# Feed-forward with double-width gelus and 16-bit integers, and another order at the end of the cross attention

## The diff under test

In the first pass the gelu takes one row block of two halves, 1,024 columns, at once; TensorE forms the four products of such a pair one behind the other, into four pairs of PSUM banks, `xTq` has four buffers, and a maximum goes over one such pair. In the second pass ScalarE's rounding writes 16-bit integers over the values, VectorE copies these into bf16, and the normalisation is shared two blocks to two in every part. In the cross attention the sums are inverted, and the inverses stored, earlier within a group's step, and the output projection of half 6 goes ahead of a part of the last half's.

```diff
@@ cross attention, SyncE, TensorE, VectorE @@
                     m = i * NG + g
+                    if g == 1 and half(i - 1) and i - 1 != LAST:
+                        store_inv(i - 1)
...
                     if g == 1 and half(i - 1) and i - 1 != LAST:
-                        store_inv(i - 1)
                         load_g_u(i - 1)
...
                             if m - 2 == OWN:
+                                for a in range(2):
+                                    project_out("o_g", LAST - 1, a)
                                 project_last(OWN)
...
-                        if g == 1 and half(i - 2) and i - 2 != LAST:
+                        if g == 1 and half(i - 2) and i - 2 < LAST - 1:
                             project_out("o_g", i - 2, x)
...
                         if g == 1:
+                            if x == 0 and half(i - 1) and i - 1 != LAST:
+                                invert_sums(i - 1)
                             if half(i - 2):
                                 add_residual("g", i - 2, x)
-                            if x == 0 and half(i - 1) and i - 1 != LAST:
-                                invert_sums(i - 1)
...
@@ feed-forward, tiles @@
-        hmax = m.sb("hmax", [P, N * HH + 1])
+        hmax = m.sb("hmax", [P, N * HC])
...
-        xTq = m.sb("xTq", [P, 2, KC, TH], BF16)
+        xTq = m.sb("xTq", [P, 4, KC, TH], BF16)
...
+        PAIRS = 4
+        pair_ps = ps[:, :, :].rearrange("p (h y) t -> p h y t", y=2)
...
+        def values_and_integers(n, a):
+
+            part = h_all[:, n, a * HH:(a + 1) * HH, :].rearrange("p (x a) t -> p x (a t)", x=2)
+            return part, part.bitcast(I16)[:, :, 0:HH * TH // 2]
...
@@ TensorE @@
-            for n in range(N):
-                pe.wait_ge(x_q, n + 1)
+            for d in range(N // 2):
                 for h in range(HC):
-                    need(pe, gelu_done, (n - 1) * HC + h + 1)
-                    for c in range(KC):
-                        mm = pe.matmul(ps[:, h, :], w1q[:, c, h * P:(h + 1) * P], xTq[:, n % 2, c, :],
-                                       start=(c == 0), stop=(c == KC - 1))
-                    mm.then_inc(mm1, 1)
-            pe.wait_ge(gelu_done, N * HC)
+                    need(pe, gelu_done, d * HC + h + 1 - PAIRS)
+                    for y in range(2):
+                        if h == 0:
+                            pe.wait_ge(x_q, 2 * d + y + 1)
+                        for c in range(KC):
+                            mm = pe.matmul(pair_ps[:, h % PAIRS, y, :], w1q[:, c, h * P:(h + 1) * P],
+                                           xTq[:, (2 * d + y) % 4, c, :], start=(c == 0), stop=(c == KC - 1))
+                        mm.then_inc(mm1[y], 1)
...
@@ ScalarE @@
-            for n in range(N):
+            for d in range(N // 2):
                 for h in range(HC):
-                    act.wait_ge(mm1, n * HC + h + 1)
-                    nc.scalar.activation(h_all[:, n, h, :], ps[:, h, :], ACT.Gelu,
+                    for y in range(2):
+                        act.wait_ge(mm1[y], d * HC + h + 1)
+                    nc.scalar.activation(h_all[:, 2 * d:2 * d + 2, h, :], pair_ps[:, h % PAIRS], ACT.Gelu,
                                          bias=b1s[:, h:h + 1], scale=s1[:, 0:1]).then_inc(gelu_done, 1)
 
             def round_h(n, a):
-                part = h_all[:, n, a * HH:(a + 1) * HH, :].rearrange("p a t -> p (a t)")
-                nc.scalar.activation(part, part, ACT.Identity, bias=magic[:, 0:1],
-                                     scale=inv[:, 1:2]).then_inc(h_round, 1)
+                part, as_int = values_and_integers(n, a)
+                nc.scalar.activation(as_int, part, ACT.Copy, scale=inv[:, 1:2]).then_inc(h_round, 1)
...
-                for k in ((0, 1), (2,))[a]:
+                for k in (2 * a,):
...
@@ GpSimd @@
-                pool.wait_ge(mm1, (n - 1) * HC)
+                need(pool, mm1[n % 2], (n // 2 - 1) * HC)
                 pool.wait_ge(x_round, n + 1)
-                nc.gpsimd.tensor_scalar(xTq[:, n % 2], xT[:, n % 2], MAGIC, None, ALU.subtract).then_inc(x_q, 1)
+                nc.gpsimd.tensor_scalar(xTq[:, n % 4], xT[:, n % 2], MAGIC, None, ALU.subtract).then_inc(x_q, 1)
...
@@ VectorE @@
-            for n in range(N):
-                for a in range(HC // 2):
-                    split = 2 if n == N - 1 and a == HC // 2 - 1 else 1
-                    for x in range(split):
-                        first, last = 2 * a + x, 2 * a + 2 - (split - 1 - x)
-                        dve.wait_ge(gelu_done, n * HC + last)
-                        nc.vector.tensor_reduce(hmax[:, n * HH + a + x:n * HH + a + x + 1],
-                                                h_all[:, n, first:last, :].rearrange("p a t -> p (a t)"), AX_X,
-                                                ALU.max, apply_absolute_value=True).then_inc(hmax_done, 1)
-            dve.wait_ge(hmax_done, N * HC // 2 + 1)
+            for d in range(N // 2):
+                for h in range(HC):
+                    dve.wait_ge(gelu_done, d * HC + h + 1)
+                    at = 2 * (d * HC + h)
+                    nc.vector.tensor_reduce(hmax[:, at:at + 2], h_all[:, 2 * d:2 * d + 2, h, :], AX_X, ALU.max,
+                                            apply_absolute_value=True).then_inc(hmax_done, 1)
+            dve.wait_ge(hmax_done, N * HC // 2)
...
-                nc.vector.tensor_scalar(hq[:, n % 2, a * HH:(a + 1) * HH, :].rearrange("p a t -> p (a t)"),
-                                        h_all[:, n, a * HH:(a + 1) * HH, :].rearrange("p a t -> p (a t)"),
-                                        MAGIC, None, ALU.subtract).then_inc(h_q, 1)
+                nc.vector.tensor_copy(hq[:, n % 2, a * HH:(a + 1) * HH, :].rearrange("p (x a) t -> p x (a t)", x=2),
+                                      values_and_integers(n, a)[1]).then_inc(h_q, 1)
...
-            def normalise_last(n):
-                dve.wait_ge(shift_done, 2 * n + 2)
-                part = residual[:, HALVES[n], NT - 1, :]
-                nc.vector.tensor_scalar(part, part, ln[:, n % 2, 2, NT - 1:NT], ln[:, n % 2, 3, NT - 1:NT], ALU.mult,
+            def normalise_odd(n, a):
+                dve.wait_ge(shift_done, 2 * n + a + 1)
+                k = 2 * a + 1
+                part = residual[:, HALVES[n], k, :]
+                nc.vector.tensor_scalar(part, part, ln[:, n % 2, 2, k:k + 1], ln[:, n % 2, 3, k:k + 1], ALU.mult,
                                         ALU.add).then_inc(norm_own, 1)
...
-            first = h_all[:, 0, 0:HH, :].rearrange("p a t -> p (a t)")
-            nc.vector.tensor_scalar(first, first, inv[:, 1:2], MAGIC, ALU.mult, ALU.add).then_inc(h_round_own, 1)
+            first, first_int = values_and_integers(0, 0)
+            nc.vector.tensor_scalar(first_int, first, inv[:, 1:2], None, ALU.mult).then_inc(h_round_own, 1)
             nc.vector.tensor_tensor(s2[:, :], scale[:, 1:2], w_scale[:, 1:2], ALU.mult).then_inc(s2_done, 1)
             dve.wait_ge(h_round_own, 1)
-            nc.vector.tensor_scalar(hq[:, 0, 0:HH, :].rearrange("p a t -> p (a t)"), first, MAGIC, None, ALU.subtract
-                                    ).then_inc(h_q, 1)
+            nc.vector.tensor_copy(hq[:, 0, 0:HH, :].rearrange("p (x a) t -> p x (a t)", x=2), first_int).then_inc(h_q, 1)
             integers(0, 1)
             dve.wait_ge(s2_done, 1)
             for n in range(N):
@@ -2008,9 +2016,9 @@
                     if n + 1 < N:
                         integers(n + 1, a)
                     add_and_measure(n, a)
-                    if a == 0 and n >= 1:
-                        normalise_last(n - 1)
-            normalise_last(N - 1)
+                    if 2 * n + a >= 1:
+                        normalise_odd(*divmod(2 * n + a - 1, 2))
+            normalise_odd(N - 1, 1)
 
 
 # ---- launch: one core; the inputs laid out, the output as the reference has it ----
```

More of the change, by code:

```diff
@@ L25 @@
 BF16 = mybir.dt.bfloat16
+I16 = mybir.dt.int16
 AX_X = mybir.AxisListType.X
@@ L1770, in ffn @@
         ps = m.ps("ps", [P, 8, TH])
+        PAIRS = 4
+        pair_ps = ps[:, :, :].rearrange("p (h y) t -> p h y t", y=2)
         (b1_in, b2_in, b2_parts_out, b2_parts_in, const_set, largest_set, turned, of_all_set, spread, scaled,
-         inverted, s1_done, b1s_done, x_round, x_q, mm1, gelu_done, hmax_done, s2_done, h_round, h_round_own, h_q,
+         inverted, s1_done, b1s_done, x_round, x_q, gelu_done, hmax_done, s2_done, h_round, h_round_own, h_q,
          mm2, y_done, st_done, st_seen, mv_done, var_done, norm_own, rstd_done, shift_done, norm_done, b2_step,
@@ L1776, in ffn @@
              "b1_in", "b2_in", "b2_parts_out", "b2_parts_in", "const_set", "largest_set", "turned", "of_all_set",
-             "spread", "scaled", "inverted", "s1_done", "b1s_done", "x_round", "x_q", "mm1", "gelu_done",
+             "spread", "scaled", "inverted", "s1_done", "b1s_done", "x_round", "x_q", "gelu_done",
```

(21 more changed lines are left out.)

## The computation

```python
def _quant_per_tensor(x):
    scale = jnp.maximum(jnp.max(jnp.abs(x)), MIN_RANGE) / QP          # QP = 127
    return (_ste_round(x / scale), scale)

def _qlinear(x2d, w, b):
    xq, sx = _quant_per_tensor(x2d)
    wq, sw = _quant_per_tensor(w)
    return (jnp.matmul(xq, wq.T) + b[None, :]) * (sw * sx)

def _L0_ffn_ref(x, w1, b1, w2, b2):                                    # w1 1024 x 256, w2 256 x 1024
    h = jax.nn.gelu(_qlinear(x.reshape(-1, D), w1, b1), approximate=False)
    return _qlinear(h, w2, b2).reshape(B, N, -1)

x = _layernorm(x + self_attention(x), axis=-1)
x = _layernorm(x + cross_attention(x, ctx_1024), axis=-1)
x = _layernorm(x + _L0_ffn_ref(x, w1, b1, w2, b2), axis=-1)
```

## The kernel as it stood

| what | value |
|---|---|
| median of 3 runs | 956.38 us (956.05 to 961.06) |
| the profiled execution's own time | 957.81 us |
| its span in the trace | 955.7 us |
| TensorE, products | 827.1 us busy, 87% of the span |
| VectorE | 726.1 us, 76% |
| ScalarE | 596.7 us, 62% |
| GpSimd | 246.9 us, 26% |
| feed-forward begins | about 846 us |
| last gelu ends, largest of h known | about 892 us, 896 us |

### Its profile

The page is one execution under the profiler, slowest core; times in us unless marked ns, Lnnn a source line. Parts: engine busy times, 40 slices in busy tenths (PEclk is TensorE's granted clock), DMA queues, the critical chain, the costliest instruction groups (busy, mean ns, idle before and its releaser), DMA issues. The chain is left out here.

```text
span 955.7 us, 17917 instructions
## 1 busy us (share of the span) xinstructions
PE 827.1 (87%) x5381; PEld 358.7 (38%) x5384; DVE 726.1 (76%) x2011; ACT 596.7 (62%) x840; POOL 246.9 (26%) x285
## 2 busy tenths in 40 slices
PE   6968559999899998999999989788999788868585
PEld 4623213333333333333333343544455434531253
DVE  2869958888788887888888942567776465779797
ACT  2632326767476775666776667466775665379885
POOL 2000021122111221112211145321333211236076
PEclk9966659999899998999999999798999978979799
DMA  7665254322113221122221323787777665321022
GB/s 243 172 205 175 61 158 118 93 71 67 49 51 93 70 71 56 51 81 70 71 70 46 103 65 112 165 237 215 205 199 212 188 183 161 102 89 67 0 78 99
DMA packets 83536, 110.50 MB, mean 116 GB/s; under 512 B 26861, under 2 KB 57970, under 8 KB 80370
## 3 DMA queue, kind: packets, MB, share of 16 engines
q1 hardware_dynamic: 81522, 109.07, 38.9%
q10 hardware_dynamic: 1920, 0.25, 0.2%
HBM read 66.12 MB, written 42.40 MB: 114 GB/s over the span
## 5 line engine op out<-in xcount | busy, mean ns | idle before, releaser
L1319 ACT ACTIVATE tl_probs<-tl_scores_ps 128x1024 f32<-128x1024 f32 (+3 forms) x384 | 294.5, 814 | 162.0 <-PE tl_scores_ps L1082 161.2
L668 DVE CUSTOM_DVE_ANT_0 sa_unused<-sa_mx_ps,sa_mask 128x512 bf16<-128x512 f32 (+3 forms) x512 | 222.1, 486 | 38.3 <-PE sa_mx_ps L651 33.5
L651 PE MATMUL sa_mx_ps<-sa_k_aug,sa_q_aug 96*128 96x512 bf16 (+3 forms) x768 | 218.8, 347 | 21.4 <-DVE sa_part_max L668 11.7
L1082 PE MATMUL tl_scores_ps<-sa_q_aug,sa_k_aug 98*128 98x512 bf16 (+3 forms) x768 | 185.9, 333 | 23.0 <-DVE sa_guard L692 6.6
L672 DVE TENSOR_REDUCE sa_part_max<-sa_mx_ps 128x1 f32<-128x512 f32 x256 | 165.0, 684 | 29.4 <-PE sa_mx_ps L651 27.3
L1097 PE MATMUL tl_u_ps<-tl_probs,sa_v_aug 128*32 128x512 f32 (+3 forms) x1536 | 167.0, 508 | 2.1 <-POOL tl_probs L1523 2.0
L1523 POOL TENSOR_SCALAR_AFFINE_SELECT tl_probs<-tl_probs 128x512 f32<-128x512 f32 x128 | 81.4, 637 | 336.4 <-ACT tl_probs L1319 336.1
L651 PEld LDWEIGHTS sa_mx_ps<-sa_k_aug,sa_q_aug 96*128 96x128 bf16 x768 | 70.8, 99 | 177.4 <-DVE sa_part_max L668 105.3
L1082 PEld LDWEIGHTS tl_scores_ps<-sa_q_aug,sa_k_aug 98*128 98x128 bf16 x768 | 64.5, 99 | 98.1 <-ACT tl_probs L1319 37.6
L1372 ACT ACTIVATE tl_probs<-tl_scores_ps 77x1024 f32<-77x1024 f32 x64 | 65.0, 1015 | 49.8 <-PE tl_scores_ps L1162 49.8
L1626 DVE TENSOR_REDUCE tl_row_max<-tl_scores_ps 128x4 f32<-128x308 f32 x128 | 54.4, 464 | 12.4 <-PE tl_scores_ps L1146 12.1
(11 more groups left out here) (172 smaller groups left out, 1056.8 us busy)
## 6 DMA issues: line engine op xcount, KB each, us to landing
u_self<-tl_u_sb SPq DMA_DIRECT2D x32, 256.0 KB, 2.5
u_cross<-tl_u_sb SPq DMA_DIRECT2D x30, 256.0 KB, 5.2
q_parts<-pj_parts SPq DMA_DIRECT2D x8, 768.0 KB, 3.7
sa_q_aug<-q_parts SPq DMA_DIRECT2D x16, 384.0 KB
xq_parts<-tl_parts SPq DMA_DIRECT2D x8, 768.0 KB, 6.6
sa_q_aug<-xq_parts SPq DMA_DIRECT2D x16, 384.0 KB, 6.2
pj_xT<-in_xT SPq DMA_DIRECT2D x8, 512.0 KB, 5.6
sa_q_aug<-q_parts SPq DMA_DIRECT2D x16, 256.0 KB
```

The source lines that it names most:

```text
L651: mm = pe.matmul(self.mx_ps[:, f % NMAX, at:at + w], self.q_aug[0:ROWS, g, h, c * P:(c + 1) * P], self.k_aug[0:ROWS, g, k0:k0 + w], start= ...
L668: last = nc.vector.tensor_tensor_reduce(self.unused[:, f % self.NMAX, at:at + w], scores_in, self.mask[:, TH - w:TH], 1.0, -3.0e38, ALU.ad ...
L1082: mm = pe.matmul(scores_ps[:, x, y, 0:w], k_self[0:ROWS + 2, g, kb * P:(kb + 1) * P], q_self[0:ROWS + 2, g, 2 * x + y, half * TH + q0:half ...
L1319: nc.scalar.activation(probs[:, u % NBUF, 2 * x:2 * x + 2, 0:w], scores_ps[:, x, :, 0:w], ACT.Exp, scale=QK_SCALE).then_inc(self_exp, 1)
```

## On the chip

Faster: a run takes 1.4% less time than it did.

The kernel takes 943.88 us (median of 4 runs, 938.1 to 949.36) against 956.62 us before (4 runs, 956.05 to 961.06): a ratio of 0.986, 95% interval 0.9815 to 0.9905. The profiled execution is the fastest of the four: 938.1 us, a span of 936.3 us.

What follows compares the result with a forecast made beforehand. The prediction took VectorE to bound both feed-forward passes: 956.4 - 2.4 (first pass) - 3.7 (second pass) - 0.8 (end of cross attention) = 949.5 us, range 946 to 954.

Steps and rivals of the forecast that it cites:

- First pass: First pass of the feed-forward: the pace goes from ScalarE's gelus to VectorE's maxima, ending 2.4 us earlier.
- the price of the double gelus: First pass of the feed-forward: gelus over 1,024 columns cost little more than 1.02 us, 32 about 35 us.
- the price of a maximum: First pass of the feed-forward: a maximum on VectorE costs 1.22 us, so 32 take 39.0 us.
- Second pass: Second pass of the feed-forward: VectorE bounds each part; cheaper integer copies less six more normalisations give 3.7 us less.
- the cheaper copies: Second pass: copying 16-bit integers takes 0.65 us, not 1.11; twelve parts give 5.5 us, two starting copies 0.5 us.
- sharing the normalisation two blocks to two: Second pass: VectorE gets six more normalisations of 0.38 us each, costing 2.3 us.
- The way to a slower end: Second pass: VectorE copies 16-bit integers at 2.3 us, kernel 970 us; slower by over 0.5% had chance 0.06.
- ScalarE close below VectorE: Second pass of the feed-forward: ScalarE, at an estimated 2.6 us a part, stays just below VectorE.
- End of the cross attention: Half 6's output products go earlier; TensorE ends no sooner, but VectorE is freed before the last half: 0.8 us less.

## Afterwards

### Why the prediction was wrong

The forecast was 949.5 us, range 946 to 954; the kernel took 943.88 us. The direction held, and so did the mechanism in the feed-forward; two terms of the sum were too small, the gain of the first pass above all. With the measured 5.0 and 5.0 us in place of 2.4 and 3.7 the same sum gives 945.6 us. The remaining 1.7 us are within what single runs scatter (938.1 to 949.36 us for this kernel).

The main cause of the gain is the feed-forward, in both passes: it fell from 109.6 to 99.6 us in the traces, 5.0 us in the pass that ends with the largest |h| known and 5.0 us in the pass with the integers. VectorE sets the pace of both, after an opening of 8.6 us in the first and 11.0 us in the second. The new feed-forward with the old attention gave a ratio of 0.9871 (0.9842 to 0.99), the whole change 0.986 (0.9815 to 0.9905); the new order of the cross attention alone gave 0.9993 (0.9959 to 1.0027).

**First pass: forecast 2.4 us less, measured 5.0.** The forecast said that VectorE's maxima would replace ScalarE's gelus as the bound, starting 6.9 us into the feed-forward, and that is what happened (843.59 - 836.70 = 6.9 us); the price of the double gelus, about 35 us for 32, came out at 35.4 us. The step that failed is the price of a maximum. It was taken as 1.22 us, the mean length of a record in the trace before, where the maxima did not follow one another directly. Once they do, one starts every 1.132 us: 31 took 35.08 us. 32 x (1.220 - 1.132) = 2.8 us covers the whole difference of 2.6 us. The row of the copies had shown the pattern before: records of 1,212 ns, but 1.11 to 1.14 us each on the chain.

```profile
L1970 DVE TENSOR_SCALAR ff_hq<-ff_h_all 128x2048 bf16<-128x2048 f32 x15 | 18.2, 1212 | 0.6 <-ACT ff_h_all L1869 0.6
```

The Trainium skill, page "VectorE: DVE Perf Modes", section on the extra latency of instructions with an SBUF source, gives 58 + FD/Accel cycles at 0.96 GHz for VectorE from SBUF to SBUF and says, of a copy, that a single operation is measured longer than that; the estimate from that row for 1,024 elements at one a cycle is 1.127 us, which agrees with the spacing of 1.13 us, not with the record of 1.21 us.

VectorE is the bound here by little: with the new feed-forward and the old attention, GpSimd's rounding of the fourth half ended 15.9 instead of 14.3 us into the pass, VectorE waited for its ninth maximum, and the pass took 46.3 us.

**Second pass: forecast 3.7 us less, measured 5.0.** The forecast had 6.0 us from the cheaper copies (5.5 on the chain, 0.5 at the start) less 2.3 us for sharing the normalisation two blocks to two instead of three to one. A run tells the two apart. With the 16-bit integers alone, and the old sharing, the pass went from 60.6 to 53.4 us: the copy is worth 7.2 us, so its price is the second step that failed. A copy took 0.58 to 0.60 us on the chain instead of the 0.65 that was guessed from a copy of as many bytes, and the old ones 1.11 to 1.14 us instead of 1.11: from the first copy of the third half on the pass went from 46.2 to 39.8 us, 6.4 us for twelve copies. The opening ahead of that went from 14.45 to 13.59 us, 0.9 us where the forecast had 0.5.

With the sharing put in as well the pass took 55.7 us, so the sharing costs 2.3 us, as forecast, but partly by luck: the chain gained seven normalisations, not six, and each lengthens a part by 0.30 us (2.72 - 2.42), not by its own 0.38. The row of the copy, 2,048 columns from 16-bit integers to bf16 in 0.69 us, is what the Trainium skill states for bf16 on the page "VectorE: DVE Perf Modes" (the perf-mode tier table: 693 ns); this case shows it for 16-bit integers.

**The way to a slower end** was that VectorE would copy 16-bit integers at the maxima's rate, 2.3 us. It took 0.69 us, so nothing of that came.

**ScalarE close below VectorE.** The forecast had it at 2.6 us a part, below VectorE, and it did not bind. With the integers alone it did not bind without the new sharing either: with three blocks of four it was busy for 42.8 of 53.4 us, and it had five roundings done before the first part ended. There the sharing is the part of the change that costs time; no run has the old sharing with the new first pass.

**End of the cross attention: forecast 0.8 us less.** From the last score product to the feed-forward it took 25.4 us before, 24.5 with the order alone, 26.7 with the whole change, and 23.7 with the projection of half 6 put back but the inverses early. The step that failed is that TensorE ends no sooner and no later. TensorE waits about 2.2 us for the last half's inverses, before and after, and then in seven of eight traces falls to the lower level of its clock, for between 3 and 4 us before and about 7 us after the change; after the change this covered the projection, which took 6.32 instead of 3.62 us. The forecast left the clock out. The traces do not show that the move lengthened that stretch, and what the order is worth, 0.8 us or nothing, is below what one trace of each kernel can tell.

**What stays open.** The medians differ by 12.7 us, the feed-forward by 10.0. Ahead of the feed-forward the two traces differ mostly in the self-attention, where nothing was changed, by its clock: 0.97 before against 1.00 after from 200 to 400 us, an estimated 6 us. TensorE is idle there twice for 2.2 to 2.5 us in both; in the one trace its clock falls behind that for some 7 us each time, in the other it doesn't. Over the eight traces of the kernel before, the changed one and six with parts of the change, the self-attention took 481 to 484 us, from its first score product to that of the cross attention, in the three with a clock of 1.00 between 200 and 300 us, and 485 to 488 us in the five with 0.97 or 0.98. The three are the ones with the whole new feed-forward; one trace of each doesn't show whether that is chance, and no run here tells how the feed-forward could act on work ahead of it, or why the clock falls behind such a wait in one execution and not in another. The range of the forecast allowed nothing for such a spread.

### What to carry to other kernels

Price an instruction that will run back to back by the spacing of such instructions on the chain, not by the length of its record in a trace where it waits: here the two differed by 0.09 us on VectorE, which is 2.8 us over 32 of them. When a change takes one engine off the bound, ask of each further piece whether its engine was about to bind; work moved onto the engine that does bind lengthens the chain, here 2.3 us for a sharing that, with the integers alone, relieved nobody. Where single runs scatter by more than the effect, compare stages between landmarks that every kernel has, and read TensorE's granted clock in a stage before its length is put down to the change.

### What the runs showed of the hardware

VectorE copies 2,048 columns of 16-bit integers to bf16 in 0.69 us a record and 0.58 to 0.60 us on the chain, against 1.21 and 1.11 to 1.14 us from f32. ScalarE writes 16-bit integers from f32 at 1.99 us for 2,048 columns, against 2.09 us for f32 with a bias operand (means of 15, after and before). A gelu over two halves costs 35.4 / 32 = 1.11 us, against 2 x 0.673 us for two of one half. Maxima over 1,024 columns that follow one another directly start every 1.13 us, with records of 1.21 us. The same 16 output products took 6.32 us at a granted clock of 0.55 and 3.62 us at 1.00. At the end of the cross attention TensorE idled 2.2 to 2.8 us in eight traces and its clock then fell to 0.50 in seven of them, for between 3 and 4 us in six and about 7 us in one; in the self-attention it fell to about 0.5 for some 7 us behind 2.2 and 2.5 us of idle time in the trace before, and stayed at 1.00 behind twice 2.3 us of it in the trace after. Among 28 runs of one kernel the six with a mean clock of 0.921 and more took 951.4 to 952.8 us, the twelve with 0.914 and less 953.4 to 964.5 us.
